# Layout of the masked content queries: tile index innermost instead of query index innermost

## What was changed

The axes of `qc` go from (group, tile, head, query) to (group, head, query, tile). Every writer and reader is adapted; the row products' results in PSUM come in the order (group, head, tile), which ACT's copy takes into account.

```diff
-        qc = sb("qc", [STACK, COLG, TILES, HG, QT], F16)
+        qc = sb("qc", [STACK, COLG, HG, QT, TILES], F16)
...
-                    last = pool.tensor_tensor(out=qc[:, c, tiles, :, :],
-                                              in0=src.unsqueeze(2).to_broadcast([STACK, n, HG, QT]),
-                                              in1=groupmask[0:STACK, :].unsqueeze(1).unsqueeze(3)
-                                              .to_broadcast([STACK, n, HG, QT]), op=ALU.mult)
+                    last = pool.tensor_tensor(out=qc[:, c, :, :, tiles],
+                                              in0=src.rearrange("p t i -> p i t").unsqueeze(1)
+                                              .to_broadcast([STACK, HG, QT, n]),
+                                              in1=groupmask[0:STACK, :].unsqueeze(2).unsqueeze(3)
+                                              .to_broadcast([STACK, HG, QT, n]), op=ALU.mult)
...
-                last = V.tensor_scalar(qc[:, :, 0:CHUNK, h, :],
-                                       q_stack[:, :, 0:CHUNK * QT].rearrange("p c (t i) -> p c t i", i=QT),
+                last = V.tensor_scalar(qc[:, :, h, :, 0:CHUNK],
+                                       q_stack[:, :, 0:CHUNK * QT].rearrange("p c (t i) -> p c i t", i=QT),
...
-                             bank[:, 0:n * HEADS].rearrange("p (c t h) -> p c t h", c=COLG, h=HG),
+                             bank[:, 0:n * HEADS].rearrange("p (c h t) -> p c t h", c=COLG, h=HG),
...
-                                 .rearrange("p (c t h) -> p c t h", c=COLG, h=HG),
+                                 .rearrange("p (c h t) -> p c h t", c=COLG, h=HG),
                                  to_rows[0:STACK, 1 - r:3 - r, :].rearrange("p a b -> p (a b)"),
-                                 qc[:, :, tiles, :, i], start=(r == 0), stop=(r == 1))
+                                 qc[:, :, :, i, tiles], start=(r == 0), stop=(r == 1))
...
-                    M(S[t % NS][c * ROWS:(c + 1) * ROWS, :], qc[:, c, t, :, :].rearrange("p h i -> p (h i)"),
+                    M(S[t % NS][c * ROWS:(c + 1) * ROWS, :], qc[:, c, :, :, t].rearrange("p h i -> p (h i)"),
```

## The computation

```python
x = x + _layernorm(_L0_attn_ref(_layernorm(x), ...))
x = x + _layernorm(_L0_ffn_ref(_layernorm(x), ...))

# in _L0_attn_ref
Q, K, V = proj(Wq, bq), proj(Wk, bk), proj(Wv, bv)         # (b, 16, 512, 8)
scores_content = jnp.einsum('bhid,bhjd->bhij', Q, K)
rel_pos = jnp.clip(pos[:, None] - pos[None, :] + 127, 0, 254)
scores_pos = jnp.einsum('bhid,ijd->bhij', Q, rel_table[rel_pos])
attn = jax.nn.softmax((scores_content + scores_pos) / sqrt(8), axis=-1)
out = jnp.einsum('bhij,bhjd->bhid', attn, V)
```

## The kernel as it stood

| what | value |
|---|---|
| time, median of 3 runs | 170.48 us (170.47 to 171.18) |
| profiled execution | 170.51 us |
| its span on the slowest core | 168.8 us |
| PE busy | 150.8 us (89%) |
| PE weight load busy | 112.3 us (67%) |
| DVE busy | 116.8 us (69%) |
| ACT busy | 106.2 us (63%) |
| POOL busy | 81.6 us (48%) |
| mean granted TensorE clock, cores | 0.976 to 1.000 |

### One profiled run, no edit

How to read it: one execution, slowest core, us unless ns; L and a number is a source line. 1 busy time by engine, 2 the same in 40 slices (tenths; PEclk the granted TensorE clock), 3 DMA queues, 4 the chain that set the end, 5 groups by cost and what they waited for, 6 DMA issues and landing times.

```text
span 168.8 us, 4452 instructions; the slowest of 8 cores (166.3 to 168.8 us)
## 1 busy us (share of the span) xinstructions
PE 150.8 (89%) x1698; PEld 112.3 (67%) x1698; DVE 116.8 (69%) x301; ACT 106.2 (63%) x268; POOL 81.6 (48%) x91
## 2 busy tenths in 40 slices
PE   6996999989999996999798997899969789999980
PEld 4853466766567664777475774677958568988970
DVE  2887569778548699467499759855784997455443
ACT  3455769877757667557588876614649845676630
POOL 5398662799993990094011000003671643576531
PEclk9999569999999999999999999999999999999998
DMA  3010240004965004800000000000000000001001
GB/s 92 7 50 9 79 123 4 6 20 119 236 177 145 0 4 109 159 0 6 0 0 0 4 4 2 0 4 4 0 0 2 4 0 0 0 6 31 0 0 31
DMA packets 7038, 6.05 MB, mean 36 GB/s; under 512 B 739, under 2 KB 6378, under 8 KB 7018
## 3 DMA queue, kind: packets, MB, share of 16 engines
q1 hardware_dynamic: 6640, 5.64, 13.2%
q10 hardware_dynamic: 378, 0.14, 0.3%
HBM read 5.01 MB, written 0.77 MB: 34 GB/s over the span
## 4 chain that ended last, share of the span: by engine, by line
PE 53%; DVE 20%; POOL 10%; issue 6%; ACT 6%; DMA 2%; POOLq 0%; DVEq 0%; ACTq 0%
PE T L1044 10%; PE O L1195 8%; PE S L1168 7%; PE S L1159 6%; DVE neg_max L693 6%; ACT probs L956 3%; PE S L1240 3%; POOL qp L493 3%; PE T L1270 3%; PE S L1242 3%; PE S L1241 3%; PE O L1270 2%; DVE probsT L700 2%; DVE recip_q L709 2%; POOL qc L483 2%
## 5 line engine op out<-in xcount | busy, mean ns | idle before, releaser
L693 DVE TENSOR_REDUCE neg_max<-S 128x1 f32<-128x512 f32 x64 | 41.2, 684 | 20.6 <-PE S L1168 20.1
L956 ACT ACTIVATE probs<-S,neg_max 128x512 f32<-128x512 f32 x64 | 43.4, 688 | 4.6 <-DVE neg_max L693 4.6
L545 POOL TENSOR_TENSOR act<-act,probsT 128x256 f32<-128x256 f32 x32 | 23.2, 732 | 45.1 <-ACT probsT L1004 44.9
L1044 PE MATMUL T<-ident,probs 128*128 128x128 f32 x256 | 35.3, 280 | 3.6 <-DVE probsT L700 3.6
L1044 PEld LDWEIGHTS T<-ident,probs 128*128 128x128 f32 x256 | 29.9, 145 | 5.7 <-ACT probs L956 4.4
L964 ACT ACTIVATE probsT<-T 128x512 f32<-128x512 f32 x34 | 20.2, 601 | 21.1 <-PE T L1044 21.0
L813 DVE SCALAR_TENSOR_TENSOR h_sb<-S,late_cols,act 128x256 f32<-128x256 f32 x30 | 14.3, 481 | 13.8 <-POOL act L545 12.6
L1159 PE MATMUL S<-k_stack,qc 96*32 96x512 f16 x256 | 20.8, 399 | 1.4 <-POOL qp L493 0.8
L700 DVE COPY probsT<-T 128x512 f32<-128x512 f32 x30 | 20.4, 681 | 1.2 <-PE T L1044 1.1
L1168 PE MATMUL S<-toep,qp 128*128 128x136 f16 (+31 forms) x128 | 20.6, 287 | 0.0
L1168 PEld LDWEIGHTS S<-toep,qp 128*128 128x128 f16 x128 | 9.9, 100 | 15.4 <-issue 14.0
(11 more groups left out here) (203 smaller groups left out, 227.3 us busy)
## 6 DMA issues: line engine op xcount, KB each, us to landing
toep<-embedding_lines_dram SPq DMA_DIRECT2D x2, 192.0 KB
k_stack<-splits_dram SPq DMA_DIRECT2D x3, 128.0 KB, 3.1
q_stack<-splits_dram SPq DMA_DIRECT2D x3, 96.0 KB, 2.7
x_in<-in_L_attn_x SPq DMA_DIRECT2D x1, 256.0 KB, 3.2
splits_dram<-h_sb SPq DMA_DIRECT2D x1, 256.0 KB, 2.0
out_dram<-xn SPq DMA_DIRECT2D x2, 128.0 KB, 1.8
splits_dram<-act SPq DMA_DIRECT2D x1, 192.0 KB, 2.4
w<-in_L_ffn_sw SPq DMA_DIRECT2D x2, 64.0 KB, 3.5
```

The costliest lines, as they stand in the source:

```text
L545: pool.tensor_tensor(out=act1[:, a, :], in0=act1[:, a, :], in1=c_sb[:, n % NA13, :], op=ALU.mult).then_inc(s_g, 1)
L693: V.tensor_reduce(neg_max[:, t:t + 1], S[t % NS][:, :], AX, ALU.max, negate=True).then_inc(s_m, 1)
L956: A.activation(probs[:, t % NE, :], S[t % NS][:, :], ACT.Exp, bias=neg_max[:, t:t + 1], accum_out=sums[:, t:t + 1]).then_inc(s_e, 1)
L1044: last = pe.transpose(bank[:, t * P:(t + 1) * P], src[:, t, :], ident[:, :])
```

## Forecast, written ahead of the run

The prediction took PE to bound the kernel for long stretches around the change. Sets three and four -1.0 us, set one -0.3 and weight loads +0.2 summed to -1.1 us, giving 169.4 us, range 168.3 to 171.1.

## Measured

Change in run time: +0.82%.

| | before | after |
|---|---|---|
| time, median | 170.50 us (170.47 to 171.18) | 171.93 us (171.85 to 172.54) |
| ratio, after to before | | 1.0082, 95% interval [1.0048, 1.0116] |
| span of the slowest core of the profiled run | 168.8 us | 170.1 us |
| PE busy | 150.8 us | 149.7 us |
| PE weight load busy | 112.3 us | 115.8 us |

What follows compares the result with a forecast made beforehand.

Steps and rivals of the forecast that it cites:

- Row products become cheap: Row products on PE: with sixteen tiles adjacent, a set of eight falls from about 1.0 us to about 0.45.
- Pool's masks stay as they are: Pool's 1,035 ns mask products: same 512 elements at about 2 ns each, so no change in time.
- The third and fourth sets lie on PE's path, so their gain goes through: Row products, sets three and four, on PE's chain: some -1.0 us together, surviving later waits on DVE.
- The first set brings 0.3 us: First set of row products (0.88 us), followed by Pool's position queries and waiting content products: -0.3 us.
- The second set brings nothing: Second set of row products: no gain, since the order of ACT's exponentials sets when its rows are moved.
- The stepped weight loads cost 0.2 us: Content products' 256 weight loads of 32 columns, now read with a step of 64 elements: slack, +0.2 us allowed.
- The path to the other side: Stepped weights load four times slower, 72 ns apart: +2.9 us, near 172.1 us; slower by over 0.5% had chance 0.16.
- DVE's first masks and ACT's reading within 0.1 us: DVE's first masks and ACT's reading of the rows: should stay as they are, within 0.1 us.

## Afterwards

### Why the prediction was wrong

The main cause of the outcome: Pool's mask products, which write the masked queries that TensorE's row products read, now read their own input with a step of eight fp16 elements (16 bytes), which took their median from 1,035 to 1,280 ns. A set of four went from 4.03 to 5.05 us or more. The third and fourth sets of masks together lost 2.2 us, and Pool came to them 1.0 us later; this was more than the 1.5 us that it had in hand, so the fourth set of row products waited for it. With this read step alone put into the kernel before, it went from 170.83 to 172.48 us (ratio 1.0099 [1.0080, 1.0119]); with the step alone taken out of the changed kernel it took 169.65 us (0.9929 [0.9905, 0.9953]) instead of the 1.0082 of the whole change. In the profiles, PE's waits for Pool between 12 and 60 us come to 1.7 us before, 4.4 in the changed kernel and 2.0 in the changed kernel without the step.

Point by point:

- **Row products become cheap: right.** The forecast was that a set of eight falls from 1.0 us to 0.45 once sixteen tiles lie side by side. A product of 256 columns fell from 622 to 278 ns and a set to between 0.22 and 0.43 us on the chain, depending on what else is in flight. With the row products alone made consecutive the kernel took 169.69 us against 170.78 (0.9935 [0.9898, 0.9971]), a gain of 1.1 us (by the mean span of all eight cores 2.0 us, 168.0 to 166.0). The forecast was 1.3 us for this term.
- **Pool's masks stay as they are: wrong, and this step decided.** The forecast put nothing for them: they "do the same 512 elements at about 2 ns each" and "should stay". The count of elements didn't change, but the order of reading did, and the forecast looked at steps only for PE's operands. The diff shows the new order in the line that turns `p t i` into `p i t`.
- **The third and fourth sets lie on PE's path, so their gain goes through: true only while Pool keeps ahead.** The chain of waits before named PE there, and hid that Pool had been busy without a gap from 30.6 to 50.6 us and handed over the last masks only 1.5 us before they were needed. In the changed kernel the third set of row products still found its masks ready, but the fourth started at 50.17 us, when the masks ended, instead of 48.39. The gain on PE was turned into waiting. With the masks' read step taken out it went through: the fourth set then started on PE's own path at 47.51 us.
- **The first set brings 0.3 us: wrong in sign.** Its products fell from 0.88 to 0.41 us, but the masks ahead of it took 3.89 us instead of 3.17, so its net is a loss of about 0.25 us.
- **The second set brings nothing: borne out.** Its eight products fell from 1.07 to 0.40 us, but ACT still moved its rows after its exponentials. PE then stood waiting for the position queries that Pool makes from them: 0.43 us before, 1.03 in the changed kernel, and 1.11 with the row products alone made consecutive.
- **The stepped weight loads cost 0.2 us: of the right kind, too small.** The loads rose from 97 to 166 ns. Their cost shows where no value mixing lies between: eight content products take 0.62 us on the chain there instead of 0.55, and 0.43 as before elsewhere. With these weights alone made consecutive the changed kernel went from 171.93 to 171.19 us (0.7 us; 0.9 by the ratios to the kernel before, 1.0082 and 1.0030). Where Pool's masks keep their old time, the slowest core seems to show no cost: 0.9929 with stepped weights (the changed kernel without the masks' read step), 0.9935 with only the row products changed. But in the second of these runs the slowest core had a lower granted clock (0.967 to 0.968 in four executions of five, against 0.978 to 0.979). The mean span of all eight cores is 166.5 us with stepped weights and 166.0 without. So the cost is about 0.5 to 0.9 us; DVE's slower masks, next point, are in the 0.5. The path to the other side that the prediction named, +2.9 us from these loads to a time near 172.1 us, did not happen; the measured 171.93 us lies close to that time by chance, in the main from another cause.
- **DVE's first masks and ACT's reading within 0.1 us: half right.** DVE's four masks took 1.47 us on the slowest core and about 1.2 on most others, instead of 0.97, but the first content product waited 0.6 us for ACT's key copies either way. ACT's reading of the rows stayed at about 390 ns.

So the sum had the net gain nearly right, if the masks had kept their time (1.2 us measured, 1.1 forecast), and lacked one term of about +2.6 us: the difference between the ratios 1.0082 and 0.9929, times 170.5 us. The same step cost only 1.7 us in the kernel before, where slow row products made PE itself late: PE waited 0.4 us there for the masks ahead of the fourth set, against 1.1 in the changed kernel.

The page "GPSIMD Engine Reference" of the Trainium skill, section "Performance pitfalls for Q7 kernels", puts a read of SBUF with more than 8 bytes between elements, by a custom kernel on Pool's Q7 cores, at about 2.9 cycles an element in place of 1.9. The traces of this product of Pool agree in direction, with a smaller rise: 1,035 to 1,280 ns at 16 bytes, 24%, where the page's ratio would give about 1,580 ns (an estimate, 1,035 times 2.9 / 1.9).

The page "SBUF — State Buffer" of the Trainium skill, section "Specifications (TRN2)", says that SBUF wants two accesses or more in each 16-byte line for full rate. The row products agree in direction: a 16-byte step made 256 columns take 622 ns, and runs of sixteen made them take 278.

### What to carry to other kernels

A layout change has a writer for every reader: go through each instruction that touches the tensor, on both its operands, and ask what step its innermost dimension now has in bytes, whichever engine it runs on. Before counting a gain on the engine that the chain names, look at the producer that feeds it in the timeline: if that engine works without gaps and finishes only a little earlier, a loss on that engine larger than its slack undoes the gain. When one side must be stepped, try where: here a stepped read made Pool's product a quarter longer, a stepped write made it 2.5 to 2.6 times as long. And where the metric is the slowest core, compare the other cores and their clocks too before calling a small cost nothing.

### What the runs showed of the hardware

- Pool's fp16 product of 512 elements on 96 partitions: 1,035 ns with reads in runs of eight and consecutive writes; 1,037 with consecutive reads and writes in runs of sixteen; 1,280 to 1,287 with reads 16 bytes apart and writes in runs of sixteen or consecutive; 2,620 with the writes 64 bytes apart (and stepped reads) and 2,702 with the writes 128 bytes apart (and reads in runs of eight).
- Those with stepped reads are also unsteady (up to 1,400 ns on the slowest core of the changed kernel), where the longest of the others, 1,037 and 1,041 ns, hardly exceed their medians of 1,035 and 1,037.
- Products over 96x32 weights, four in flight, moving side in steps of 16 bytes: 622 ns for 256 columns against 274 for consecutive ones. Consecutive columns cost 0.42 ns each (381 ns for 512, 274 for 256), which leaves about 167 ns as fixed; by this estimate the stepped columns cost 1.78 ns each, about four times as much. No run had fewer than four in flight.
- A load of 32 columns of weights 128 bytes apart took 166 ns, one of consecutive columns 97.
